# Splitting the experts' weights on ScalarE and VectorE instead of GpSimd

## What was changed

All low parts of the routed experts go to VectorE and all their high parts to ScalarE; GpSimd keeps its part of the shared expert's first split and the scatters. Pieces 0 to 6 of the next expert are split in the last block of the present one at the same chunks as before, piece 7 at that block's end, and pieces 8, 9 and 10 in the expert's own first block (high parts at chunks 0, 1, 2, low parts at 1, 2, 3). As a two-tile block can now be first, last, both or neither, ScalarE and VectorE run all two-tile blocks of an expert in one loop, with branches on the registers `fresh` and `ending` around the splits. The copies to `dest` and `wcol` move from the end of a block to its chunk 10, and the decoding of the next expert's block counts (`take_digit`) from chunk 3 to the expert's end.

```diff
-    LOW_DVE = list(range(NC - FREED - 1))
-    LOW_POOL = [j for j in range(NC) if j not in LOW_DVE]
-    HIGH_POOL = [NC - 2, NC - 1]
-    LOW_EARLY = [j for j in LOW_POOL if j not in HIGH_POOL]
-    HIGH_ACT = [j for j in range(NC) if j not in HIGH_POOL]
+    LOW_IN, LOW_END = NC - FREED - 1, 1
+    LOW_LATE = list(range(LOW_IN + LOW_END, NC))
...
-        HIGH_AT = {j + FREED: j for j in HIGH_ACT if j + FREED < NC - 1}
-        LOW_AT = {j + FREED + 1: j for j in LOW_DVE}
+        HIGH_AT = {j + FREED: j for j in range(LOW_IN)}
+        HIGH_LATE_AT = {i: j for i, j in enumerate(LOW_LATE)}
+        LOW_AT = {j + FREED + 1: j for j in range(LOW_IN)}
+        LOW_LATE_AT = {1 + i: j for i, j in enumerate(LOW_LATE)}
         TAKE_X = (5, 7)
+        TAKE_META = NC - 1
...
@@ GpSimd @@
-            def add_final(size, nxt):
...
-                for q in range(size):
-                    add_tile(q)
-                    if q < len(LOW_EARLY):
-                        split_low(nxt, LOW_EARLY[q])
-                for j in HIGH_POOL:
-                    split_late(nxt, j)
...
+                for q in range(2):
+                    add_tile(q)
+                with pool.If(final_kind(pool, regs) != 1):
+                    add_tile(2)
...
@@ ScalarE @@
+                    if e is not None and c in HIGH_LATE_AT:
+                        with when(fresh):
+                            split_high(e, HIGH_LATE_AT[c])
                     if nxt is not None and c in HIGH_AT:
-                        split_high(nxt, HIGH_AT[c])
+                        with when(ending):
+                            split_high(nxt, HIGH_AT[c])
...
                 if nxt is not None:
-                    for j in HIGH_ACT:
-                        if j not in HIGH_AT.values():
+                    with when(ending):
+                        for j in range(LOW_IN, LOW_IN + LOW_END):
                             act.wait_ge(down_done, g * NC + (j + 1))
                             split_high(nxt, j)
...
@@ VectorE @@
+            def when(flag):
+                return nullcontext() if flag is None else dve.If_ne(flag, 0)
...
+                    if e is not None and c in LOW_LATE_AT:
+                        with when(fresh):
+                            split_low(e, LOW_LATE_AT[c])
                     if nxt is not None and c in LOW_AT:
-                        split_low(nxt, LOW_AT[c])
+                        with when(ending):
+                            split_low(nxt, LOW_AT[c])
+                    if e is not None and not last and c == TAKE_META:
...
+                        dve.tensor_copy(dest[:, :], meta[:, :, 0])
+                        dve.tensor_copy(wcol[:, :], meta[:, :, bass.ds(e, 1)].rearrange("p q a -> p (q a)"))\
+                            .then_inc(meta_ready, 1)
...
                 low(NC - 1)
...
                 for k in range(KD):
                     low_xT(g + 1, k)
...
                     for q in range(size):
                         dve.tensor_scalar(ysb[:, q, :], ps[Y_BANK[q]][:, 0:D], wcol[:, q:q + 1], None, ALU.mult)\
                             .then_inc(y_taken, 1)
+                if nxt is not None:
+                    with when(ending):
+                        for j in range(LOW_IN, LOW_IN + LOW_END):
+                            split_low(nxt, j)
...
             def expert(e, nxt):
-                more = blocks_more(dve, regs)
-                with dve.If(more > 0):
-                    with dve.Fori(0, more):
-                        routed(2, e, None)
+                kind, more = final_kind(dve, regs), blocks_more(dve, regs)
+                dve.reg_mov(fresh, 1)
+                dve.reg_mov(twos, more + (kind & 1))
+                dve.reg_mov(left, more)
+                with dve.If_ne(twos, 0):
+                    with dve.Fori(0, twos):
+                        dve.reg_alu(ending, left, 1, ALU.min)
+                        dve.reg_alu(ending, ending, 1, ALU.bitwise_xor)
+                        routed(2, e, nxt, fresh, ending)
...
+                        dve.reg_mov(fresh, 0)
...
+                with dve.If(kind != 1):
+                    routed(WIDE, e, nxt, fresh, None)
...
+                take_digit(dve, regs)
```

More of the change, by code:

```diff
@@ L1 @@
-from contextlib import ExitStack
+from contextlib import ExitStack, nullcontext
 import concourse.bass as bass
@@ L241, in graph_attention_and_routed_experts @@
         high_dve, high_act, low_dve, low_pool = sem("high_dve"), sem("high_act"), sem("low_dve"), sem("low_pool")
-        high_pool, piece_open, rows_open = sem("high_pool"), sem("piece_open"), sem("rows_open")
+        rows_open = sem("rows_open")
         x_loaded, xT_psum, xTf_ready, xTh_ready, xT_ready = (
@@ L279, in low_wait @@
         def low_wait(eng, e, j):
[L281 to L287, removed]
+            if not (isinstance(e, int) and e == 0):
+                eng.wait_ge(low_dve, e * NC + (len(FIRST_LOW_DVE) - NC + j + 1))
+            elif j in FIRST_LOW_DVE:
+                eng.wait_ge(low_dve, FIRST_LOW_DVE.index(j) + 1)
             else:
-                eng.wait_ge(low_pool, e * len(LOW_POOL) + (len(FIRST_LOW_POOL) - len(LOW_POOL) + LOW_POOL.index(j) + 1))
+                eng.wait_ge(low_pool, FIRST_LOW_POOL.index(j) + 1)
         def high_wait(eng, e, j):
@@ L297, in high_wait @@
                     eng.wait_ge(high_dve, j // 2 + 1)
-            elif j in HIGH_POOL:
-                eng.wait_ge(high_pool, e * len(HIGH_POOL) + (HIGH_POOL.index(j) + 1 - len(HIGH_POOL)))
             else:
-                eng.wait_ge(high_act, e * len(HIGH_ACT) + (ODD - len(HIGH_ACT) + HIGH_ACT.index(j) + 1))
+                eng.wait_ge(high_act, e * NC + (ODD - NC + j + 1))
         def slot_of(e, j):
@@ L480, in _ @@
                                    ALU.add).then_inc(xnT_whole, 1)
-            def split_low(e, j):
-                high_wait(pool, e, j)
-                pool.tensor_tensor(piece(WL, j), raw(e, j), piece(WH, j).bitcast(F32),
+            for j in FIRST_LOW_POOL:
+                high_wait(pool, 0, j)
+                pool.tensor_tensor(piece(WL, j), raw(0, j), piece(WH, j).bitcast(F32),
                                    ALU.subtract).then_inc(low_pool, 1)
[L488 to L505, removed]
             pool.wait_ge(slots_ready, 1)
@@ L518, in _ @@
                     in_=xn[:, OWN + q, :], in_offset=None).then_inc(rows_moved, 16)
-            late = pool.alloc_register("pool_late")
-            pool.reg_mov(late, NSH * NC - len(HIGH_POOL) + 1)
-            split_early(1, NSH - 1)
-            for j in HIGH_POOL:
-                split_late(1, j)
-            block_no, tile_no = pool.alloc_register("pool_block"), pool.alloc_register("pool_tile")
-            pool.reg_mov(block_no, NSH)
+            tile_no = pool.alloc_register("pool_tile")
             pool.reg_mov(tile_no, OWN + 1)
@@ L544, in add_tile, with expert @@
                     in_=ysb[:, q, :], in_offset=None, compute_op=ALU.add).then_inc(rows_moved, 16)
-            def add_final(size, nxt):
-                pool.reg_add(block_no, block_no, 1)
-                pool.reg_mov(late, pool.snap(block_no, min_val=NSH + 1, max_val=NSH + MAX_ROUTED // 2) * NC
-                             + (1 - len(HIGH_POOL)))
-                for q in range(size):
-                    add_tile(q)
-                    if q < len(LOW_EARLY):
-                        split_low(nxt, LOW_EARLY[q])
-                for j in HIGH_POOL:
-                    split_late(nxt, j)
-            def expert(e, nxt):
+            def expert():
                 more = blocks_more(pool, regs)
@@ L564, in expert @@
                             add_tile(q)
-                        pool.reg_add(block_no, block_no, 1)
                 with pool.Else():
                     pass
-                kind_now = final_kind(pool, regs)
-                with pool.If(kind_now != 1):
-                    add_final(WIDE, nxt)
+                for q in range(2):
+                    add_tile(q)
+                with pool.If(final_kind(pool, regs) != 1):
+                    add_tile(2)
                 with pool.Else():
-                    add_final(2, nxt)
+                    pass
                 take_digit(pool, regs)
             regs = load_words(pool, "pool")
-            with nc.Fori(1, NEXP, engines=[pool.engine], head_slot={pool.engine: 0}) as e:
-                expert(e, e + 1)
+            with nc.Fori(1, NEXP, engines=[pool.engine], head_slot={pool.engine: 0}):
+                expert()
         @block.scalar
@@ L682, in store_own, with compute @@
                               ysb[:, 0:size, :]).then_inc(y_stored, 16)
-            def compute(g, t, size, nxt, first=False, rows_next=True, regs=None, last=False):
+            def when(flag):
+                return nullcontext() if flag is None else act.If_ne(flag, 0)
+            def compute(g, t, size, e, nxt, first=False, rows_next=True, fresh=None, ending=None, last=False):
                 n = size * P
```

(103 more changed lines are left out.)

## The computation

```python
def _swiglu(x, w1, w2, w3):
    a = x @ w1
    return a * sigmoid(a) * (x @ w2) @ w3

gate_out = x @ gate_w + routing_bias
top_v, top_i = top_k(gate_out, 4)
weights = softmax(where(chosen > 0, gate_out, -1e20)) * chosen
out = _swiglu(x, sw1, sw2, sw3)
for e in range(16):
    out = out + _swiglu(x, w1[e], w2[e], w3[e]) * weights[..., e:e + 1]
```

## Where the time went without the edit

| | |
|---|---|
| median of 3 runs | 946.03 us (945.37 to 946.89) |
| the profiled execution: time, span | 945.79 us, 943.8 us |
| busy over the span | PE 95%, DVE 70%, ACT 49%, POOL 33% |
| busy from 650 to 750 us | PE 95.95, DVE 83.41, ACT 58.76, POOL 40.27 us |
| chunks of `hid` | 286 in 26 blocks: 3 shared, 22 routed, 1 last |
| starts of three following chunks of a two-tile block on PE | 569.62, 571.73, 573.85 us |
| `dest`, `wcol` copies on VectorE | 0.16 us each |
| ACT's `w_high` L635, 350 to 930 us | 135 of them, mean 0.838 us, idle before them 8.9 us, `issue` |

### One profiled run, no edit

One profiled execution on the slowest core, in us unless ns is written; L12 is line 12 of the kernel. 1 busy time (PEld: TensorE's weight loads), 2 busy tenths in 40 slices (PEclk: granted clock), 3 DMA queues, 4 the chain that ended last, 5 costly groups with the idle time before them and its releaser, 6 DMA issues.

```text
span 943.8 us, 19965 instructions
## 1 busy us (share of the span) xinstructions
PE 895.6 (95%) x6350; PEld 860.2 (91%) x6350; DVE 663.9 (70%) x1210; ACT 463.6 (49%) x934; POOL 314.0 (33%) x246
## 2 busy tenths in 40 slices
PE   6999997999989989999999999999989999999987
PEld 5888887999989989998999899999989998999987
DVE  5576779854554644579657987676789888878795
ACT  2565134333444634456444563645556555664552
POOL 2100121067630051114512444151344465416253
PEclk9999999999999999999999999999999999999999
DMA  9990223223461441246334663543476646745422
GB/s 350 307 244 1 101 81 119 74 100 108 141 185 24 108 114 31 43 129 185 95 71 120 190 187 92 129 109 77 117 206 172 172 115 200 201 140 140 130 58 77
DMA packets 65089, 123.71 MB, mean 131 GB/s; under 512 B 7330, under 2 KB 36852, under 8 KB 65020
## 3 DMA queue, kind: packets, MB, share of 16 engines
q1 hardware_dynamic: 44588, 99.52, 34.7%
q0 software_dynamic: 10064, 12.89, 8.0%
q10 hardware_dynamic: 10400, 10.83, 4.2%
HBM read 97.79 MB, written 26.60 MB: 132 GB/s over the span
## 4 chain that ended last, share of the span: by engine, by line
PE 75%; DVE 13%; issue 7%; ACT 3%; DMA 1%; DVEq 1%; ACTq 0%; SPq 0%
PE bank L1310 38%; PE bank L1321 13%; PE bank L1329 8%; DVE hl L1087 8%; PE bank L1236 6%; PE bank L1284 5%; DVE hid L1097 2%; ACT hid L708 1%; ACT hh L696 1%; PE bank L1265 1%; PE bank L1202 1%; DVE xTl L925 1%; DMA cv<-in_attn_cols 1%; DVE w_low L931 0%; PE bank L1207 0%
## 5 line engine op out<-in xcount | busy, mean ns | idle before, releaser
L1087 DVE TENSOR_TENSOR hl<-hid,hh 128x256 fp32r<-128x256 f32 (+3 forms) x286 | 238.7, 835 | 142.1 <-ACT hh L696 142.0
L1310 PE MATMUL bank<-xTh,w_high 128*128 128x256 f32 (+5 forms) x1144 | 257.9, 307 | 8.4 <-issue 7.0
L696 ACT ACTIVATE hh<-hid 128x256 fp32r<-128x256 f32 (+3 forms) x286 | 131.0, 458 | 271.7 <-DVE hid L1097 187.0
L1310 PE MATMUL bank<-xTh,w_low 128*128 128x256 f32 (+5 forms) x1144 | 249.8, 300 | 0.0
L1310 PE MATMUL bank<-xTl,w_high 128*128 128x256 f32 (+5 forms) x1144 | 249.2, 299 | 0.5 <-DVE xTl L925 0.5
L542 POOL DMA_INDIRECT token_sums<-ysb,dest x51 | 81.9, 1606 | 413.4 <-DVE ysb L1138 321.0
L485 POOL TENSOR_TENSOR w_low<-stage,w_high 128x768 fp32r<-128x768 f32 x76 | 160.6, 2115 | 127.7 <-ACT w_high L635 83.4
L1310 PEld LDWEIGHTS bank<-xTh,w_high 128*128 128x128 f32 (+1 forms) x1144 | 179.6, 187 | 13.2 <-issue 9.3
L1097 DVE TENSOR_TENSOR hid<-hid,bank 128x256 f32<-128x256 f32 (+3 forms) x286 | 133.6, 467 | 73.6 <-PE bank L1310 70.3
L1310 PEld LDWEIGHTS bank<-xTl,w_high 128*128 128x128 f32 (+1 forms) x1144 | 184.1, 186 | 1.4 <-DVE xTl L925 0.9
L1310 PEld LDWEIGHTS bank<-xTh,w_low 128*128 128x128 f32 (+1 forms) x1144 | 184.4, 186 | 0.5
(11 more groups left out here) (166 smaller groups left out, 655.4 us busy)
## 6 DMA issues: line engine op xcount, KB each, us to landing
stage<-in_w_ffn SPq DMA_DIRECT2D x180, 384.0 KB, 3.3
expert_inputs<-fill SPq DMA_DIRECT2D x19, 546.0 KB, 12.1
xg<-expert_inputs ACTq DMA_DIRECT2D x23, 409.5 KB, 4.0
adj_sb<-in_adjT SPq DMA_DIRECT2D x1, 7744.0 KB, 24.1
stage<-in_w_ffn SPq DMA_DIRECT2D x18, 304.0 KB, 2.9
token_sums<-ysb ACTq DMA_DIRECT2D x3, 384.0 KB, 2.8
out<-token_sums SPq DMA_DIRECT2D x1, 1152.0 KB
xres<-in_x SPq DMA_DIRECT2D x2, 512.0 KB, 5.1
```

The costliest lines, as they stand in the source:

```text
L696: act.activation(hh[0:r, c % 2, 0:n], hid[0:r, c % 2, 0:n], ACT.Copy).then_inc(hh_ready, 1)
L1087: dve.tensor_tensor(hl[0:r, c % 2, 0:n], hid[0:r, c % 2, 0:n], hh[0:r, c % 2, 0:n].bitcast(F32), ALU.subtract).then_inc(hl_ready, 1)
L1310: last = pe.matmul(ps[bank[c % 2]][0:r, 0:n], w[:, o:o + r], x[:, k, 0:n], start=(s == 0), stop=(s == len(terms) - 1))
```

## Measured

New time over old: 0.9775, so faster.

The kernel after takes 925.0 us (median of 4 runs, 923.45 to 925.4) where the kernel before takes 945.93 us in the same comparison: a ratio of 0.9775, 95% interval 0.9758 to 0.9792, so 20.9 us less. The profiled execution has a span of 923.5 us against 943.8 us.

The account below looks back on a forecast made before the run. The prediction took TensorE to set the end in the expert stage, idle almost only in waits for VectorE's `hl`. It summed 946 - 18 + 5 = 933 us, 8 times in 10 between 926 and 942 us.

Parts of the forecast that it names:

- The main cause: Expert stage: GpSimd's weight splits, not VectorE's own work, stretch `hl` and make TensorE's 20.0 us of waits.
- the gain: TensorE's waits for `hl`, 350 to 930 us: taking the routed experts' splits off GpSimd removes about 18 of 20.0 us.
- the loss at the ends of blocks: Block ends: meta copies, one more split and register work cost about 5 us over some 10 to 16 ends.
- the copies to `dest` and `wcol` ahead of the last `hl`: Block end on VectorE: two meta copies, 0.32 us, now stand ahead of the last `hl` and cost about 0.2 us.
- the register work: Ahead of the next block's first product: next expert's register work and one 0.95 us split cost 0.1 to 0.5 us.
- room for four more splits an expert: VectorE takes four more low parts of about 0.95 us for each expert, yet gets lighter on the whole.
- The time of a chunk on TensorE: Inside a two-tile block: 2.12 us a chunk on TensorE, so VectorE's about 1.8 us fits.
- The way to a slower kernel: One block holds eleven splits, VectorE lags 1.5 us each expert: 24 us back, about 952 us; slower had chance 0.08.

## Afterwards

### Why the prediction had the right cause and missed the size

**The main cause.** GpSimd's weight splits held VectorE's subtractions of two SBUF operands, and TensorE stood still while it waited for one of them, `hl`, the low part of the hidden value. With GpSimd's splits cut to 8 columns and nothing else changed, the kernel before falls from 946.42 to 914.13 us and the mean of `hl` from 1012 to 426 ns; with operations of the old sizes put back on GpSimd, on a buffer that nobody reads, the kernel after rises from 925.0 to 945.4 us. The change took those splits away and gained 20.9 us.

The prediction named this mechanism. In the run with the unneeded operations an `hl` of 0.42 us took 1.39 us and ended 0.28 us behind the GpSimd operation beside it, while `hid`, the product ahead of `hl`, which takes one operand from PSUM, stayed at 0.41 us. This was no single case: from 350 us on, all 46 `hl` of 128x256 that took over 0.6 us in the kernel before, and all 40 in that run, end 0.28 to 0.29 us behind the end of a subtraction or copy on GpSimd. Which row begins first does not tell who is held: the `hl` of 3.12 us in the kernel before begins 0.44 us ahead of the GpSimd row behind which it ends. The Trainium skill, page "SBUF — State Buffer", section "Who interferes with whom", has VectorE's second SBUF input and GpSimd's reads go through one shared port, which one of them holds for a whole instruction; these traces agree on the hold.

**The step that failed: the gain.** The prediction took the gain from freeing VectorE as "about 18 us", most of the 20.0 us that the matmul rows show as waits for `hl`, as if that were the most to be had. It was about 32 us, by the run with GpSimd's splits cut. The weight loads show 28.9 us in 40 waits where the matmul rows show 20.0 in 28, because a matmul's row of 0.28 us covers the start of a wait: undisturbed, the next matmul starts after 0.12 us. Restarts of about 0.1 us each (0.50 us for a pair of matmuls instead of 0.39) come on top, by estimate. The Trainium skill, page "Perfetto Trace Analysis", section "Identifying the Most-Contended Engine", calls the busy share of the matmul rows no good measure of how close TensorE is to its limit and names that of the weight loads as one to use instead. These traces agree: with GpSimd's splits cut the span fell by 31.8 us, the idle time of the weight loads by 28.8 and that of the matmul rows by 19.9, so the weight loads came nearer to what there was to gain.

**The second size: the loss at the ends of blocks.** The prediction gave about 5 us for them, though its own prices at 10 to 16 ends (0.2 us for copies, 0.1 to 0.5 us for a split and register work) add up to 3 to 11 us. With the decoding of the block counts taken away from the expert's end the kernel takes 914.53 us instead of 925.0, so the loss was about 10.5 us. Its place was foretold, its make-up only in part: the copies to `dest` and `wcol` ahead of the last `hl`, priced at 0.2 us an end, left no wait that can be put down to them (the one wait of 0.2 us for `hl` in the weight loads of the kernel after stands also in those of the kernel before with GpSimd's splits cut, where these copies are at their old place); the register work, priced together with the split at 0.1 to 0.5 us, outlasted the split that it could hide behind (0.95 us, with VectorE idle for 0.55 us more at the end looked at) and made TensorE wait for `hid` 12 times, 10.9 us in all and up to 1.2 us.

The two errors went opposite ways: 32 less 10.5 is about 21 us, measured 20.9, where the prediction had 18 less 5, or 13 us, and the time lies 1 us below its range of 926 to 942 us. That it comes so near is luck: errors of about 14 and 5 us partly cancel.

**What held.** VectorE had room for four more splits an expert, as foretold: its busy time fell from 663.9 to 605.9 us. With the decoding moved as well, the kernel that makes all splits on VectorE and ScalarE (914.53 us) is as fast as the one that leaves GpSimd's out (914.13 us). The time of a chunk on TensorE, 2.12 us, holds too, though two of the three starts listed for it, 571.73 and 573.85 us, are those of weight loads (the matmuls start at 571.84 and 573.96). The way to a slower kernel, a VectorE that lags by 1.5 us in each expert (24 us at all 16 experts, in a sum of 952 us that leaves the 5 us out), did not come: a split takes 951 ns in the kernel after and not 1118, and it takes 951 also in the kernel before once GpSimd's splits are cut, so these too had been held.

### What to carry to other kernels

Where an engine's instruction has two very different durations for one shape, look at what its neighbour runs at that moment before calling the engine overloaded: moving work onto the held engine can make it lighter. Read TensorE's waits from its weight loads as well as from its matmuls; here the matmul rows' waits, 20.0 us, were no upper bound of the 32 us that could be gained. And look at where register work stands: here it cost nothing that shows in the middle of a block with slack, and about 10.5 us ahead of the first instruction that the next block waits for, though a split of 0.95 us ran in front of it.

### What was not expected of the hardware

GpSimd's scatters, 1.8 us each in the kernel after, do not hold VectorE: with 46 of them between 350 and 910 us and no other GpSimd work there, `hl` stays at 425 ns, the same as with those of 1.6 us in the kernel with shortened splits (426 ns). The 30 `hl` of 128x256 that ran beside a scatter in the kernel after took 423 ns in the mean, the others 426.

```profile
L511 POOL DMA_INDIRECT token_sums<-ysb,dest x46 | 82.3, 1788 | 473.9 <-DVE ysb L1120 344.9 <-DMA token_sums<-ysb,dest 102.5 <-issue 26.5
```

And 18 or so register instructions (the count is from the code) at the end of each expert, on VectorE and as many on ScalarE, were worth 10.5 us over 16 experts, half of what the whole change brought.
